# Position attention's exponentials at expert 3 instead of expert 6, its sums one expert earlier, and its weighted products ahead of the final part of the group before

### What is the reference?

```python
hn = layernorm(x, ln1_w, ln1_b)
qkv = hn @ in_proj_w.T + in_proj_b
...
scores = jnp.einsum('sbnd,tbnd->bnst', q, k) / np.sqrt(HEAD_DIM)
scores = jnp.where(causal[None, None], scores, -jnp.inf)
probs = jax.nn.softmax(scores, axis=-1)
attn = jnp.einsum('bnst,tbnd->sbnd', probs, v).reshape(s, b, h)
attn = attn @ out_proj_w.T + out_proj_b
x1 = x + attn
hn2 = layernorm(x1, ln2_w, ln2_b).reshape(s * b, h)
rp = jax.nn.softmax(hn2 @ router_w.T, axis=-1)
topw, topi = jax.lax.top_k(rp, K)
gates = jnp.sum(jax.nn.one_hot(topi, E, dtype=hn2.dtype) * topw[..., None], axis=1)
hmid = jax.nn.gelu(jnp.einsum('th,ehf->tef', hn2, w1), approximate=False)
y = jnp.einsum('tef,efh->th', hmid * gates[:, :, None], w2)
return x1 + y.reshape(s, b, h)
...
x = x + s * g    # g = silu of the value returned above
```

### What was edited?

Three places are edited. ScalarE takes the exponentials of the position attention in expert 3, behind the silu of the group before, instead of in expert 6 (the first group keeps them where they were). VectorE takes the sums of the exponentials in expert 4 instead of 5, the sums of the weighted products in expert 5 instead of 6, and the division in expert 6 instead of 7. GpSimd makes the weighted products before, instead of after, the two operations of `finish_group`, the final part of the group before. No operation is added or dropped.

```diff
 # GpSimd, group()
+                if pos:
+                    products_pv(m + 1, h, range(h * HALF, (h + 1) * HALF))
                 if not first:
                     finish_group(g - 1, m if h else m - 1, 1 - h)
-                if pos:
-                    products_pv(m + 1, h, range(h * HALF, (h + 1) * HALF))
                 if ahead:
                     store(g, m, h)
 # ScalarE, group()
                         if e == min(step + 5, EXP - 1):
-                            if pos:
+                            if pos and first:
                                 attention_exp(m + 1, h)
                             router_exp(g + 1)
                     if not first and e == 3:
                         z_silu(g - 1, m if h else m - 1, 1 - h)
+                        if pos:
+                            attention_exp(m + 1, h)
 # VectorE, group(), not first
                         if ahead and e == step + 3:
                             router_logits(g + 1)
+                        if pos and e == step + 3:
+                            score_sum(m + 1, h)
                         if pos and e == step + 4:
-                            score_sum(m + 1, h)
+                            sum_pv(m + 1, h, own)
                         if pos and e == step + 5:
-                            sum_pv(m + 1, h, own)
-                        if pos and e == EXP - 1:
                             attention_out(m + 1, h)
```

### What does the profiler show before the change?

One profiled execution on the slowest core, in us unless ns is written; L12 is line 12 of the kernel. 1 busy time (PEld: TensorE's weight loads), 2 busy tenths in 40 slices (PEclk: granted clock), 3 DMA queues, 4 the chain that ended last, 5 costly groups with the idle time before them and its releaser, 6 DMA issues.

```text
span 1519.1 us, 31706 instructions
## 1 busy us (share of the span) xinstructions
PE 1424.5 (94%) x10016; PEld 883.6 (58%) x10016; DVE 1230.0 (81%) x2699; ACT 904.9 (60%) x2141; POOL 983.3 (65%) x1033
## 2 busy tenths in 40 slices
PE   4799999999989999999999989699999999898998
PEld 2366666666654466666666654244555566676676
DVE  5699999999977699999999977556566778989874
ACT  3777877777742577877787752334334444454454
POOL 5699999999931599999999941233234454445430
PEclk9899999999999999999999999899999999999999
DMA  5001101011120001101111142000000000000000
GB/s 152 14 19 33 32 21 26 22 24 31 26 74 0 19 19 33 31 21 24 24 24 31 25 113 59 0 0 1 0 0 0 1 1 1 8 8 7 14 8 15
DMA packets 35740, 36.52 MB, mean 24 GB/s; under 512 B 6271, under 2 KB 25814, under 8 KB 35670
## 3 DMA queue, kind: packets, MB, share of 16 engines
q1 hardware_dynamic: 35588, 35.62, 9.4%
q10 hardware_dynamic: 82, 0.02, 0.0%
HBM read 14.66 MB, written 2.10 MB: 11 GB/s over the span
## 4 chain that ended last, share of the span: by engine, by line
PE 71%; DVE 18%; issue 5%; POOL 3%; ACT 2%; ACTq 0%; DVEq 0%; DMA 0%; POOLq 0%; PEldq 0%
PE bank L1932 8%; PE bank L1995 7%; PE bank L2092 7%; PE bank L1970 4%; PE bank L1946 4%; PE bank L1954 4%; PE bank L1988 4%; PE bank L1937 4%; PE bank L2086 3%; PE bank L2334 3%; PE bank L2150 3%; PE bank L2161 3%; PE bank L2151 3%; PE bank L2325 3%; PE bank L2196 3%
## 5 line engine op out<-in xcount | busy, mean ns | idle before, releaser
L1090 ACT ACTIVATE scratch<-bank,big,scratch 128x128 f32<-128x128 f32 x512 | 229.6, 461 | 35.7 <-DVE big L1477 35.7
L699 POOL TENSOR_TENSOR scratch<-scratch,pow_half 128x8 f32<-128x8 f32 x128 | 212.1, 1657 | 11.6 <-POOL scratch L695 2.0
L1015 ACT ACTIVATE scratch<-bank 128x512 f32<-128x512 f32 x192 | 114.9, 598 | 118.4 <-PE bank L1937 96.3
L782 POOL TENSOR_TENSOR big<-big 128x512 f32 (+1 forms) x128 | 163.9, 1280 | 2.9 <-DVE big L1495 2.5
L1488 DVE TENSOR_TENSOR_SCAN big<-big,bank 128x512 f32<-128x512 f32 x128 | 155.5, 1215 | 2.3
L1932 PE MATMUL bank<-scratch 128*128 128x512 f32 x256 | 138.4, 624 | 6.7 <-ACT scratch L1010 6.4
L2334 PEld LDWEIGHTS bank<-scratch 128*128 128x128 f32 x1024 | 123.4, 194 | 29.1 <-issue 24.5
L1274 ACT ACTIVATE scratch<-bank 128x512 f32<-128x512 f32 x128 | 70.6, 596 | 113.2 <-PE bank L2334 89.1
L1995 PE MATMUL bank<-big,scratch 128*128 (+1 forms) x256 | 132.0, 597 | 0.0
L2092 PE MATMUL bank<-big,scratch 128*128 (+1 forms) x256 | 131.6, 596 | 0.0
L2334 PE MATMUL bank<-scratch 128*128 128x128 f32 x1024 | 124.9, 278 | 4.8 <-DVE rot_raw L1822 3.3
(11 more groups left out here) (236 smaller groups left out, 3429.6 us busy)
## 6 DMA issues: line engine op xcount, KB each, us to landing
scratch<-scratch SPq DMA_DIRECT2D x112, 128.0 KB, 2.3
big<-in_L_attn_x SPq DMA_DIRECT2D x16, 256.0 KB, 4.5
scratch<-in_L_attn_W SPq DMA_DIRECT2D x4, 512.0 KB
scratch<-big SPq DMA_DIRECT2D x16, 128.0 KB, 2.2
out<-big SPq DMA_DIRECT2D x8, 256.0 KB, 2.3
scratch<-big SPq DMA_DIRECT2D x16, 127.8 KB, 2.2
scratch<-in_L_ffn_wqkv SPq DMA_DIRECT2D x2, 768.0 KB
scratch<-in_L_attn_h_w SPq DMA_DIRECT2D x4, 256.0 KB
```

The costliest lines, as they stand in the source:

```text
L699: pool.tensor_tensor(rnorm[:, m % 2, h8], sumsq_c[:, h8], pow_half[:, 0:HEADS], ALU.pow).then_inc(rnorm_done.sem, 1)
L782: pool.tensor_tensor(batch(y_all, b), batch(y_all, b), ch[:, s % 2], ALU.add).then_inc(y_added.sem, 1)
L1015: ins = act.activation(out_ap, in_ap, ACT.Copy)
L1090: ins = act.activation(probs[:, eo, r], bank[4 + eo][:, r * KEYS:(r + 1) * KEYS], ACT.Exp, scale=rnorm[:, m % 2, HEADS + h:HEADS + h + 1], ...
```

### How long did it take before?

| what | value |
|---|---|
| time, median of 3 (lowest to highest) | 1529.66 us (1526.65 to 1530.86) |
| profiled execution: time, span | 1520.79 us, 1519.1 us |
| TensorE matmul busy | 1424.5 us (94%) |
| VectorE busy | 1230.0 us (81%) |
| GpSimd busy | 983.3 us (65%) |
| ScalarE busy | 904.9 us (60%) |
| chain that ended last | PE 71%, DVE 18%, issue 5%, POOL 3%, ACT 2% |

### What was predicted before the run?

VectorE and TensorE alternate on the chain, so what stands between layernorm and TensorE counts. Added chain less two gains: about 4.0 us in three groups and 2.9 in two, 18 us, giving 1545 us, range 1535 to 1555.

### Faster or slower?

Change in run time: +1.3%.

The changed kernel took 1547.24 us (median of four runs, 1546.83 to 1550.01); the kernel before, run beside it, 1528.16 us (1521.93 to 1530.86). The ratio is 1.0134, with a 95% interval of 1.0110 to 1.0159: slower by 19 us. The profiled executions took 1546.83 us (span 1544.0 us) and 1520.79 us (span 1519.1 us); the profiled one of before is faster than all four of its timed runs, so the spans differ by more, 24.9 us. The trace of the changed kernel has 31711 instructions against 31706: five more table loads on ScalarE, one in each of the five groups, though the program lists no new operation.

A forecast was written before the change was run, and what follows sets the result against it.

The forecast's parts named there:

- that chain: Expert groups: layernorm end to maxima, table load, exponential, load back and gelu replace 0.5 us of transposes; 7.1 us more, or 6.0.
- The two gains: Per group, taken off the chain: 1.7 us for the layernorm and about 1.4 for the sums of the exponentials with their reciprocal.
- the layernorm would no longer run beside GpSimd's final product: VectorE's four layernorm operations take 1.12 us instead of 2.81 with GpSimd's product later, saving 1.7.
- the forecast's way to a faster kernel: ScalarE hardly waits, faster layernorm and earlier sums remove TensorE's 2.96 us in five groups; near 1515 us, faster 0.07.
- the sums of the exponentials: On VectorE, 0.95 us on the chain, about 1.4 with their reciprocal, move into its new wait.
- a table load of 1.28 us: On ScalarE, between the maxima and the exponential, in each group's new chain; 1.28 us.
- a case in which this load would fall away: On ScalarE, the exponential finds its table loaded by the silu ahead of it; 6 us fewer.
- The load back to the gelu: On ScalarE, a second table load after the exponential, ahead of the gelu; 1.28 us.
- the main link: Exponentials put ahead of expert 4's gelu make ScalarE stand still until the maxima; TensorE gets through expert 5, then waits.

### Why was the prediction right, and where its sum was off?

The main cause is a wait put ahead of work that did not need it. ScalarE does its instructions in order; at expert 3 the exponentials were not yet possible, because VectorE made their maxima only behind the next group's layernorm. In the trace ScalarE stood with the exponential for 7.73 us of one group, the gelus of experts 4 and 5 stood behind it, and TensorE's waits for gelus in the expert groups rose from 1.6 to 26.7 us. Three kernels show it. With the exponentials back at expert 6 and the other two parts kept, the kernel took 1511.2 us instead of 1547.2. With the exponentials moved alone it took 1562.2. With the exponentials at expert 3 but taken of a weight tile that lay ready, so that ScalarE had nothing to wait for, it took 1510.9.

*The direction and the size.* The forecast was 1545 us, 1535 to 1555, slower with a chance of 0.85; it was 1547.24. It started from the order on ScalarE and asked what TensorE would wait for, and that chain came true but for one table load, told below: the maxima ended 3.9 us after the layernorm in a group of the half with long rows and 2.8 us after it in one of the half with short rows, as forecast (1378.14 to 1382.03, and 1340.28 to 1343.10).

*The two gains.* The forecast took off 1.7 us per group because the layernorm would no longer run beside GpSimd's final product: it went from 2.81 to 1.11 us. TensorE's waits for it fell by 8.8 us, close to the 8.5 of five groups, though not evenly: in the trace before they were 2.96 us in two of the groups and about 1.2 us in the other three, where the forecast's way to a faster kernel took 2.96 us in all five. The forecast also took off 1.4 us per group, 7 us in all, for the sums of the exponentials, which would fall into VectorE's wait. They did, with 1.44 us to spare, but this term was too large: besides the wait for the layernorm, TensorE's wait for GpSimd's copy of the attention is what fell, by 2.8 us. Together the gains were priced at 3.1 us in each of five groups, 15.5 us; put on alone they made the kernel 15.9 us faster in the medians, but from one profile to the other the expert groups became only 11.3 us shorter (295.8 to 284.5 us, from the matmul that started at 1223.33 us in the kernel before to the end). So the agreement of 15.5 with 15.9 is in part luck. The two parts were not run apart. "GPSIMD Engine Reference", section 8, of the Trainium skill says that GpSimd shares its SBUF interfaces with VectorE and that a VectorE instruction contends with it in a two-port mode or with two SBUF inputs; the trace shows the 2.81 against 1.11 us, but not the mode.

*A table load that was not paid.* The forecast charged a table load of 1.28 us between the maxima and the exponential. In the changed kernel the load ran before the wait, at 1373.05, while ScalarE would have stood idle anyway. From the end of the maxima to the next up-projection on TensorE it took 2.6 us (1382.03 to 1384.65), where the forecast had 3.7, about 5 us too much in five groups. It had named a case in which this load would fall away, but for another reason, that the silu would have left the table in place; the silu did not, there is a load behind it. The load back to the gelu did cost its 1.28 us: it began at 1382.71 and the first gelu followed at 1384.01. The Trainium skill, "ScalarE: Activation LUTs", section "What ACT_TABLE_LOAD costs", gives 1283 ns for the load, which the trace confirms, and 1380 ns more for a drain at every switch, of which the trace shows nothing here.

*A term that was missing.* The forecast did not ask what TensorE's clock does when a wait grows. In the five groups of the changed kernel TensorE waited 3.7 to 5.8 us for the gelus, and over the four matmuls behind each of these waits the granted clock averaged 0.50 to 0.62, against 1.00 behind the 2.96 us of the kernel before; the experts' matmuls took 11.3 us more in the profile. With spare matmuls filling the waits, the kernel took 1537.6 us, 9.6 us less. So of the 36 us that the exponentials' new place cost (1547.2 against 1511.2), about a quarter to a third was clock.

*The sum.* Between the two profiles, the waits for gelus grew by 25.1 us where the forecast's chain makes 33.3 (three groups of 7.1 and two of 6.0), the gains were 11.6 us where it had 15.5, and the matmuls became 11.3 us longer where it had nothing: 24.8 us instead of 17.8. The medians differ by 19.1 us, close to the forecast's 18, because the kernel before was slower in its median than in its profile. The direction and the main link were forecast; that the size came so close is luck in part.

*What stays open.* With the exponentials put back the kernel beat the one before by 15.9 us in the medians, but TensorE's waits for the layernorm and for GpSimd's copy, added up over the two profiles, fell only from 15.1 to 4.5 us, by 10.6. The mean granted clock of each run says where to look for the rest. In the 13 runs of the kernel before beside the experiments it was 0.989 in the fastest (1521.4 us) and 0.982 in the slowest (1531.6 us), and in its profiled execution (1520.8 us) 0.989. The kernel with the exponentials put back had 0.987 to 0.989 in all four runs. The five runs of the kernel before with such a clock have a median of 1523.6 us, 12.4 us above the 1511.2. So most of the rest goes with a lower clock in the slower executions of the kernel before. No trace is of one of these, so where in them the clock fell, and why, is not shown.

### What carries over to other kernels?

Before an operation is moved forward in the program of an engine that works in order, look up when its input is ready, not when its engine is free: here the input was ready at 1374.5 us in the trace before, and the new place was ahead of a gelu that had run at 1364.2 us, so the engine stood, with the gelus that TensorE needed behind it. A change of several parts is worth taking apart: two of these three were a gain of 15.9 us, and one a loss of about 36. And a wait on TensorE is to be priced together with the slower matmuls that may follow it, here 11.3 us on top of 25.1 us of waiting.

### What did the runs show of the hardware that was not expected?

TensorE's granted clock was 1.00 after standing still for 2.96 us in the kernel before. In the changed one it averaged 0.62, 0.54 and 0.50 over the four matmuls of 128x512 behind waits of 3.70, 4.24 and 5.80 us, and they took 3.12, 3.61 and 3.78 us instead of 1.88. The length of the wait alone does not decide it: with the exponentials moved alone, TensorE stood twice for 2.95 us, and behind it four transposes took 0.66 us at a clock of 1.00 in one group and 1.12 us at 0.50 in another. Eight or ten matmuls that nobody used, put into each of the long waits, made the kernel faster, 1537.6 instead of 1547.2 us.

A table load does not have to cost time: placed right behind the silu, the exponential's load (1.28 us) ran before the wait for its data, and the 7.73 us of standing came after it.
